# A curvature-flow kernel: K reaches the image by an accumulating DMA transfer, with a new order on all engines

## The edit

The step K becomes: the product that makes K also multiplies by alpha x DT, its clip uses bounds scaled by the same factor (two new per-partition scalars), K lies in the half of `slope` that held its reciprocal, and GpSimd issues a DMA transfer that adds it to the half image. VectorE's instruction that added K is gone; its addition of H waits for the transfer. H is computed and clipped one period later than before, into the other half of `slope`; `uyy` has one buffer in place of two. On GpSimd the low part is made at the start of the next period. All four orders change. In the diff below the parts of the form that doesn't run and some declarations are left out.

```diff
-    LAST_FIELD = "uxx"
+    LAST_FIELD = "uxy"
...
-        ux2, uy2, cross, uyy = pair("ux2"), pair("uy2"), pair("cross"), pair("uyy")
+        ux2, uy2, cross = pair("ux2"), pair("uy2"), pair("cross")
+        uyy = sb("uyy", [P, HALF])
         slope = [sb(f"slope{j}", [P, 2, HALF]) for j in range(2)]
         uxy2 = sb("uxy2", [P, HALF])
-        par = sb("par", [P, 4])
-        a_raw, b_raw, a_dt, b_dt = (par[:, i:i + 1] for i in range(4))
+        par = sb("par", [P, 6])
+        a_raw, b_raw, a_dt, b_dt, a_top, a_low = (par[:, i:i + 1] for i in range(6))
...
+            def add_k(t, c):
+                pool.wait_ge(k_clipped, done(t, c))
+                pool.sem_inc(k_taken, 1)
+                pool.dma_start(half(c), slope[c % 2][:, 1, :], accum_op=ALU.add).then_inc(k_added[c % 2], 16)
+
             def period(t, k, kind, r):
+                if exists(kind, k - 5) and goes_on(kind, k - 5):
+                    low(t, k - 5)
                 if exists(kind, k - 1):
                     second_terms(t, k - 1)
                     numerator_h(t, k - 1)
-                if exists(kind, k - 4) and goes_on(kind, k - 4):
-                    low(t, k - 4)
+                    if tame:
+                        add_k(t, k - 1)
...
             def square_ux(t, c, fresh):
                 if not fresh:
-                    act.wait_ge(updated, done(t, c - 2))
+                    act.wait_ge(h_ready, done(t, c - 2))
...
-            def copy_uyy(t, c, fresh):
+            def copy_uyy(t, c, first):
                 act.wait_ge(ready["uyy"], done(t, c))
-                if not fresh:
-                    act.wait_ge(k_added, done(t, c - 2))
-                nc.scalar.activation(uyy[c % 2][:, :], ps["uyy"][:, :], ACT.Copy).then_inc(uyy_copied, 2)
+                if not first:
+                    act.wait_ge(prod_k, done(t, c - 1))
+                nc.scalar.activation(uyy[:, :], ps["uyy"][:, :], ACT.Copy).then_inc(uyy_copied, 2)
...
+                    square_uxy(t, k - 1, kind == "first" and k == 1)
                     power(t, k - 1)
+                    inverse_k(t, k - 1)
+                if exists(kind, k):
+                    copy_ux(t, k, fresh)
+                    square_ux(t, k, fresh)
+                if exists(kind, k - 3) and ends(kind, k - 3):
+                    scale(r, k - 3)
+                if exists(kind, k - 4) and goes_on(kind, k - 4):
+                    next_high(t, k - 4, kind, r)
+                if exists(kind, k - 1):
                     log_power(t, k - 1)
                 if exists(kind, k):
-                    copy_ux(t, k, fresh)
-                if exists(kind, k - 3) and ends(kind, k - 3):
-                    scale(r, k - 3)
-                if exists(kind, k - 1):
-                    inverse_k(t, k - 1)
-                if exists(kind, k):
-                    square_ux(t, k, fresh)
                     square_uy(t, k, fresh)
                 if exists(kind, k - 1):
                     inverse_h(t, k - 1, kind == "first" and k == 1)
                 if exists(kind, k):
-                    square_slope(t, k, fresh)
-                    copy_uyy(t, k, fresh)
-                if exists(kind, k - 4) and goes_on(kind, k - 4):
-                    next_high(t, k - 4, kind, r)
-                if exists(kind, k):
-                    square_uxy(t, k, first)
+                    copy_uyy(t, k, first)
+                    square_slope(t, k)
                     logs(t, k)
...
+            for bound, clip_at in ((a_top, CURVATURE_CLIP), (a_low, -CURVATURE_CLIP)):
+                nc.vector.tensor_scalar(bound, a_dt, clip_at, None, ALU.mult).then_inc(param_step, 1)
+            dve.wait_ge(param_step, 8)
...
-                    dve.wait_ge(inv_h_ready, done(t, c - 2))
+                    dve.wait_ge(updated, done(t, c - 2))
...
             def curvature_k(t, c):
                 dve.wait_ge(num_k_ready, done(t, c))
                 dve.wait_ge(inv_k_ready, done(t, c))
-                nc.vector.tensor_tensor(uyy[c % 2][:, :], ps["uxx"][:, :], slope[c % 2][:, 1, :],
-                                        ALU.mult).then_inc(k_ready, 2)
-
-            def clip_k(t, c):
-                K = uyy[c % 2][:, :]
-                dve.wait_ge(k_ready, done(t, c))
-                nc.vector.tensor_scalar(K, K, CURVATURE_CLIP, -CURVATURE_CLIP, ALU.min, ALU.max).then_inc(k_clipped, 2)
+                K = slope[c % 2][:, 1, :]
+                stt(K, ps["uxx"][:, :], a_dt, K, ALU.mult, ALU.mult).then_inc(k_ready, 2)
 
             def curvature_h(t, c):
                 dve.wait_ge(num_h_ready, done(t, c))
                 dve.wait_ge(inv_h_ready, done(t, c))
-                nc.vector.tensor_tensor(ux2[c % 2][:, :], ux2[c % 2][:, :], inverse[:, :], ALU.mult).then_inc(h_ready, 2)
+                nc.vector.tensor_tensor(slope[c % 2][:, 0, :], ux2[c % 2][:, :], inverse[:, :], ALU.mult).then_inc(
+                    h_ready, 2)
+
+            def clip_k(t, c):
+                K = slope[c % 2][:, 1, :]
+                dve.wait_ge(k_ready, done(t, c))
+                nc.vector.tensor_scalar(K, K, a_top, a_low, ALU.min, ALU.max).then_inc(k_clipped, 2)
 
             def clip_h(t, c):
-                Hh = ux2[c % 2][:, :]
+                Hh = slope[c % 2][:, 0, :]
                 dve.wait_ge(h_ready, done(t, c))
                 nc.vector.tensor_scalar(Hh, Hh, CURVATURE_CLIP, -CURVATURE_CLIP, ALU.min, ALU.max).then_inc(h_clipped, 2)
 
-            def add_k(t, c):
-                K = uyy[c % 2][:, :]
-                dve.wait_ge(k_clipped, done(t, c))
+            def update(t, c):
+                K, Hh = slope[c % 2][:, 1, :], slope[c % 2][:, 0, :]
+                dve.wait_ge(h_clipped, done(t, c))
                 if tame:
-                    stt(half(c), K, a_dt, half(c), ALU.mult, ALU.add).then_inc(k_added, 2)
-                else:
-                    nc.vector.tensor_scalar(K, K, a_dt, None, ALU.mult).then_inc(k_added, 2)
-
-            def add_h(t, c):
-                K, Hh = uyy[c % 2][:, :], ux2[c % 2][:, :]
-                dve.wait_ge(h_clipped, done(t, c))
-                dve.wait_ge(k_added, done(t, c))
-                if tame:
+                    dve.wait_ge(k_added[c % 2], t * 4 + 16 * (c // 2 + 1))
                     stt(half(c), Hh, b_dt, half(c), ALU.mult, ALU.add).then_inc(updated, 2)
...
                     term_uxx(t, k - 1)
+                    determinant(t, k - 1)
                     term_uxy(t, k - 1)
-                    determinant(t, k - 1)
                 if exists(kind, k - 2):
-                    add_h(t, k - 2)
+                    curvature_h(t, k - 2)
+                    clip_h(t, k - 2)
+                if exists(kind, k - 1):
+                    curvature_k(t, k - 1)
                 if exists(kind, k):
                     clip("ux", t, k)
                     clip("uy", t, k)
                     multiply_first(t, k)
                 if exists(kind, k - 3) and ends(kind, k - 3):
                     blend(t, k - 3, r)
-                if exists(kind, k - 1):
-                    curvature_k(t, k - 1)
+                if exists(kind, k - 2):
+                    update(t, k - 2)
                 if exists(kind, k):
                     sum_squares(t, k, kind == "first" and k < 2)
                 if exists(kind, k - 1):
-                    curvature_h(t, k - 1)
                     clip_k(t, k - 1)
-                    clip_h(t, k - 1)
-                    add_k(t, k - 1)
                 if exists(kind, k):
                     clip("uyy", t, k)
                     term_uyy(t, k)
+                    clip("uxx", t, k)
...
                     derivative("ux", k)
+                if exists(kind, k - 1):
+                    subtract_square(t, k - 1)
+                if exists(kind, k):
                     if not first:
                         pe.wait_ge(cross_term, done(t, k - 1))
                     derivative("uy", k)
-                if exists(kind, k - 1):
-                    subtract_square(t, k - 1)
-                if exists(kind, k):
                     pe.wait_ge(ux2_ready, done(t, k))
                     derivative("uyy", k)
-                    pe.wait_ge(uy2_ready, done(t, k))
-                    derivative("uxy", k)
                     if not first:
                         pe.wait_ge(k_ready, done(t, k - 1))
                     derivative("uxx", k)
+                    pe.wait_ge(uy2_ready, done(t, k))
+                    derivative("uxy", k)
```

More of the change, by code:

```diff
@@ L197, in curvature_flow @@
         k_clipped = sem("k_clipped")
+        h_clipped = sem("h_clipped")
         h_ready = sem("h_ready")
-        h_clipped = sem("h_clipped")
-        k_added = sem("k_added")
+        k_added = [sem(f"k_added{j}") for j in range(2)]
         diff_sum = sem("diff_sum")
@@ L207, in curvature_flow @@
         blended = sem("blended")
-        stage_done, stage_free, split_whole = sem("stage_done"), sem("stage_free"), sem("split_whole")
```

(30 more changed lines are left out.)

## The computation

```python
def step(u, _):                                  # 10 times; DT = 0.01
    ux, uy, uxx, uxy, uyy = _derivs(u)           # Sobel 3x3, of first and second order, clipped to +-10
    g2 = ux * ux + uy * uy
    denK = jnp.maximum(1.0 + g2, EPS)
    K = jnp.clip((uxx * uyy - uxy * uxy) / (denK * denK + EPS), -5.0, 5.0)
    denH = jnp.sqrt(1.0 + g2 + EPS)
    H = ((1 + uy*uy) * uxx - 2 * ux * uy * uxy + (1 + ux*ux) * uyy) / (2.0 * denH ** 3 + EPS)
    H = jnp.clip(H, -5.0, 5.0)
    diff = jnp.clip(alpha * K + beta * H, -1.0, 1.0)
    u = u + DT * diff
    u = jnp.pad(u[:, :, 1:-1, 1:-1], ((0, 0), (0, 0), (1, 1), (1, 1)), mode='edge')
    return (u, None)
u, _ = jax.lax.scan(step, x, None, length=10)
x = 0.7 * u + 0.3 * x                            # then conv3x3, relu, conv3x3, + x
```

## The kernel as it stood

| what | us |
|---|---|
| median of 3 runs (lowest to highest) | 38702.09 (38700.71 to 38704.57) |
| the profiled execution, its time | 38698.44 |
| its span | 38696.7 |
| VectorE busy | 34434.0 (89%) |
| TensorE busy, matmuls | 34434.2 (89%) |
| ScalarE busy | 33167.9 (86%) |
| GpSimd busy | 20465.8 (53%) |

### One profiled run, no edit

How to read it: one execution, slowest core, us unless ns; L and a number is a source line. 1 busy time by engine, 2 the same in 40 slices (tenths; PEclk the granted TensorE clock), 3 DMA queues, 4 the chain that set the end, 5 groups by cost and what they waited for, 6 DMA issues and landing times. The chain is left out here.

```text
span 38696.7 us, 453600 instructions
## 1 busy us (share of the span) xinstructions
PE 34434.2 (89%) x126400; PEld 23294.9 (60%) x126400; DVE 34434.0 (89%) x33108; ACT 33167.9 (86%) x33722; POOL 20465.8 (53%) x7685
## 2 busy tenths in 40 slices
PE   5888888888888888888888888888888888889999
PEld 3666666666666666666666666666666666666666
DVE  8999999999999999999999999999999999993111
ACT  5999999999999999999999999999999999994333
POOL 3555555555555556555555555555555555550000
PEclk9999999999999999999999999999999999999999
DMA  5333333333333333333333333333333333333333
GB/s 189 83 83 82 82 75 78 83 83 82 82 83 83 82 79 74 81 83 83 83 82 83 83 83 76 77 81 83 83 83 82 83 83 80 73 82 83 87 87 85
DMA packets 2687511, 3261.71 MB, mean 84 GB/s; under 512 B 2266180, under 2 KB 2266308, under 8 KB 2364740
## 3 DMA queue, kind: packets, MB, share of 16 engines
q1 hardware_dynamic: 2686276, 3247.70, 33.5%
HBM read 582.33 MB, written 268.44 MB: 22 GB/s over the span
## 5 line engine op out<-in xcount | busy, mean ns | idle before, releaser
L646 PE MATMUL tame_slot<-tame_split,tame_M 128*128 128x512 f32 x51200 | 15156.1, 418 | 4131.5 <-DVE tame_ux L517 3386.6
L646 PEld LDWEIGHTS tame_slot<-tame_split,tame_M 128*128 128x128 f32 x51200 | 9160.8, 190 | 10140.8 <-issue 2690.5
L646 PE MATMUL tame_slot<-tame_halo,tame_M 128*128 128x512 f32 x51200 | 14319.2, 402 | 0.0
L356 POOL TENSOR_TENSOR tame_split<-tame_U,tame_split 128x1024 fp32r<-128x1024 f32 x2560 | 6232.0, 2434 | 12755.0 <-ACT tame_split L391 12755.0
L646 PEld LDWEIGHTS tame_slot<-tame_halo,tame_M 128*128 128x128 f32 x51200 | 9757.9, 191 | 2513.8
L368 POOL TENSOR_TENSOR tame_ux<-tame_ux,tame_cross 128x1024 f32<-128x1024 f32 x2560 | 8071.5, 3153 | 433.4 <-POOL tame_ux L362 433.4
L362 POOL TENSOR_TENSOR tame_ux<-tame_ux,tame_uy 128x1024 f32<-128x1024 f32 x2560 | 6161.8, 2407 | 972.6 <-DVE tame_uy L517 972.6
L431 ACT ACTIVATE tame_slope<-tame_slope 128x2048 f32<-128x2048 f32 x2560 | 4895.4, 1912 | 0.0
L656 PE MATMUL tame_slot<-tame_uxy,tame_unit 128*128 128x512 f32 x10240 | 4810.6, 592 | 5.4 <-DVE tame_slot L540 5.4
L426 ACT ACTIVATE tame_slope<-tame_slope 128x1024 f32<-128x1024 f32 x2560 | 2716.8, 1061 | 2141.4 <-issue 2139.4
L559 DVE TENSOR_TENSOR tame_uyy<-tame_slot,tame_slope 128x1024 f32<-128x1024 f32 x2560 | 3132.2, 1223 | 945.6 <-PE tame_slot L656 938.1
(11 more groups left out here) (74 smaller groups left out, 38207.5 us busy)
## 6 DMA issues: line engine op xcount, KB each, us to landing
tame_halo<-tame_split SPq DMA_DIRECT2D x2560, 520.0 KB
tame_halo<-tame_split SPq DMA_DIRECT2D x2560, 260.0 KB
tame_halo<-tame_split SPq DMA_DIRECT2D x5120, 65.0 KB
tame_U<-in_x SPq DMA_DIRECT2D x256, 512.0 KB, 3.9
tame_stage<-in_x SPq DMA_DIRECT2D x128, 1024.0 KB, 4.9
mixed<-tame_stage SPq DMA_DIRECT2D x128, 1024.0 KB, 6.4
out<-res SPq DMA_DIRECT2D x672, 192.0 KB
xin<-mixed SPq DMA_DIRECT2D x344, 256.0 KB, 4.6
```

The costliest lines, as they stand in the source:

```text
L356: nc.gpsimd.tensor_tensor(split_rows(c, 1), half_rows(c), split_rows(c, 0).bitcast(F32), ALU.subtract).then_inc(lo_ready, 2)
L646: last = nc.tensor.matmul(ps[name][:, b * BANK:(b + 1) * BANK], M[0:lanes, matrix, :], rows(c, part)[:, b * y:(b + 1) * y, :], start=(n < ...
```

## Measured

The edit saved 4.3% of the run time.

The changed kernel takes 37043.67 us (median; 37028.25 to 37065.42) against 38703.21 us for the kernel before, a ratio of 0.9572 (95% interval 0.9555 to 0.9588): 4.3% faster, 1660 us less. Spread over the 2560 periods of the loop, that is 0.65 us a period.

What follows compares the result with a forecast made beforehand. VectorE bounds the kernel before, at 12.92 of 13.33 us a period; afterwards ScalarE's 12.37 plus 0.25 for waits gives 12.62. Saving 0.71 us times 2560 takes 1.8 ms off 38702: 36900 us, range 36350 to 38650.

Steps and rivals of the forecast that it cites:

- The main cause, that VectorE loses its addition of K: VectorE, mid-loop: removing the addition of K takes away 1.19 us a period, leaving about 11.7 of 12.92 us.
- The new order is laid out to hide the transfer: All engines' orders: K clipped late, H moved to the next period, squares and exponentials spread so ScalarE need not idle.
- The transfer's time and the room for it: From K's clip to H's addition: accumulating transfer takes 6 to 8 us, fitting under 9.3 us with GpSimd's issue.
- three instructions that I took out of the room: VectorE's loop: addition of H (1.45), one product (about 1.21) and the clip (0.69), 3.3 us in sum.
- ScalarE, at 12.37 us of work a period, becomes the limit: Mid-loop: ScalarE's unchanged work becomes the longest; with no waits at all, about 36250 us.
- 0.25 us a period for waits: Waits between engines, added to ScalarE's 12.37 us: period of 12.62 us, 0.71 us less than before.
- The way to the slower side: Accumulating transfer takes 11 us or more, VectorE waits every period: 14.3 us, about 41200 us; chance of slower 0.19.

## Review

### Why the prediction was right

The forecast was 36900 us, between 36350 and 38650; 37044 us were measured. The cause that it named is the one that acted. That the number came within 0.4% is in part luck, because two misses cancelled.

**The main cause, that VectorE loses its addition of K, held.** VectorE was the busiest engine before: 484.4 of 500 us mid-loop (away from the turns from one group of four images to the next), 13.32 us a period. The addition held it 1.19 us a period, and the transfer took it over. With the order, the waits and the transfer all kept, and only that addition put back on VectorE (the transfer going to a buffer that nobody reads), periods went from 12.39 to 13.57 us and the kernel took 39893 us, 3.1% more than before the change. So the new order, the transfer and the changed instructions of VectorE cost 39893 - 38693 = 1200 us by themselves, and the addition that left VectorE gives back 39893 - 37044 = 2850; the difference is the gain of 1660 us. Whether some other order would do better with the addition on VectorE and no transfer is not shown: both kernels made to test it ran into waits between VectorE and GpSimd.

**The new order is laid out to hide the transfer: held, for one more reason than was given.** With the transfer in the old order the kernel took 40413 us. VectorE waited 0.53 us a period on average for the landing, and its additions of H ran into GpSimd's sums and took 1953 ns on average in place of 1443.

**The transfer's time and the room for it: right.** I estimated 6 to 8 us, against 9.3 us of room for it and GpSimd's issue. It landed 6.0 us after the issue, which began 0.6 us after K's clip; 6.6 us in all. From the end of K's clip to the next addition of H there were 15315.81 - 15306.69 = 9.1 us, and VectorE waited for a landing in 8 of 779 periods. (Of the three instructions that I took out of the room, one is the sum of squares and not a product; the sum of 3.3 us holds.) The Trainium skill's page "DMA: Bandwidth & Descriptors", in "Anatomy of one DMA — SWDGE (gpsimd) path", fits such a transfer as 2.0 us plus its bytes over 436 GB/s, by which 512 KB would take an estimated 3.2 us. The trace doesn't agree: this accumulating transfer, beside the exchange of neighbours' pixels, took 6.0 us, about twice that, and the measurement decides.

**ScalarE, at 12.37 us of work a period, becomes the limit: near in size, wrong as a mechanism.** Mid-loop periods came to 12.39 us with ScalarE 98.9% busy. But with one of its instructions left out (its busy time 182.6 of 200 us in place of 197.8) periods stayed at 12.39, and ScalarE waited. With VectorE's clip of H left out (0.69 us) they fell to 12.25, and there ScalarE is full. What holds 12.39 us is a path through both engines in their fixed orders, which lies barely over ScalarE's own sum. The order is tightly laid: with one logarithm moved onto the path the kernel took 42239 us, and with one reciprocal moved off it 38716, because then VectorE and ScalarE waited for each other at the sum of squares.

**0.25 us a period for waits: missed in both directions, which cancelled.** Mid-loop ScalarE has next to no waits, and the gain is 0.93 us a period instead of the forecast 0.71; that is 0.93 x 2560 = 2380 us. Some 700 us of it, 2380 - 1660, are given back. About 480 of them go at the 31 turns to the next four images and the end of the last: the 13 periods around a turn lie 30 us over mid-loop, against 15 before. About 200 go elsewhere, most of them in 62 odd periods of about 14.8 us, in which VectorE's clip of H starts behind a sum of GpSimd. I hadn't looked at the turns, and the forecast had no such collision. The trace shows longer DMA waits there: the mix's load lands in 6.7 us (4.9 before), its store in 10.1 (6.4), and ScalarE waited 163 us for loads of the mix and the images between 15000 and 25000 us, in some ten turns, about as much as these turns grew. With the new order, K added by VectorE and no transfer, the turns were stretched about as before and ScalarE waited for no load. With K added by VectorE and a transfer to a buffer that nobody reads it waited 132 us for them. So the longer turns come with the transfer. That they come from its load on the DMA engines fits, but is not shown: the two kernels also differ in their periods and in where VectorE adds K.

**The way to the slower side didn't come.** A transfer of 11 us or more was named, with VectorE waiting for it in every period; it took 6.6 with its issue. The danger that the runs found is another: GpSimd and VectorE holding each other up. With K added by VectorE in the new order, and GpSimd thereby 0.8 us ahead of the clip of H, the clip took 2.13 us in place of 0.69 and the kernel 42105 us.

### What to carry to other kernels

Moving an elementwise addition from the busiest engine to an accumulating transfer pays up to its full length, if the order leaves the transfer the time to land: here 6.6 us under 9.1. The next limit caps it: here 0.93 of 1.19 us were gained mid-loop. Before counting on the next engine's sum of work as the new bound, follow the path of dependences through the engines' fixed orders and ask which instruction of GpSimd runs beside which of VectorE; a shift of about a microsecond cost more here than the change gained. Multiply a mid-loop saving only after checking what happens at the turns.

### What the runs showed of the hardware that was not expected

In these traces VectorE and GpSimd hold each other up until the other's instruction is done, and the one that starts first wins. VectorE's clip of 128x1024 floats takes 0.69 us where nothing holds it up; begun 0.2 to 1 us after GpSimd's second sum it takes 2.7 down to 1.9 us and ends about half a microsecond after the sum, which takes its 2.40. Begun 0.03 to 0.11 us before that sum the clip keeps its 0.69 and the sum takes 2.85 to 2.94. The kernel after lives on this margin: nearly all of its odd mid-loop periods of 14.8 us (61 of 62) are those in which the clip came second, as here.

```profile
16040.70 2.73 DVE L584 TENSOR_SCALAR tame_slope<-tame_slope 128x1024 f32<-128x1024 f32 x1 [0.46 <-DVE tame_slope L573]
```

```profile
16040.47 2.40 POOL L369 TENSOR_TENSOR tame_ux<-tame_ux,tame_cross 128x1024 f32<-128x1024 f32 x1 [0.17 <-POOL tame_ux L363]
```

VectorE instructions with both inputs in SBUF suffer too: the addition of H 3.13 us in place of about 1.3 with the transfer in the old order, the sum of squares 2294 ns on average in place of 1226 with GpSimd's sum delayed behind the clip of H. The Trainium skill's page "SBUF — State Buffer", in "Who interferes with whom", says that the two engines share a pair of ports under an exclusive lock, that a VectorE instruction with two inputs in SBUF contends for it with a GpSimd instruction that reads SBUF, and that the order of issue decides who blocks. The traces agree for the addition of H: 3.13 us when it began 0.31 us behind GpSimd's second sum, 1.28 in the kernel after, where it begins as that sum ends. The clip has one input only, and no row here shows why it is held up.

The clip of K with per-partition scalars as bounds took 0.81 us in every run that had it, against 0.69 with constants. With the transfer in the old order it stood in the same place as before, and took 0.81 us there with the new bounds against 0.69.
